# 47 expert tiles in place of 48 in a fused attention and mixture-of-experts layer

### Which function is being tuned?

```python
xn = layernorm(x)
# attention: scores = q k^T / 4 + slope * (k - q), causal, softmax, times v, out_w, out_b
# experts:
scores = sigmoid(xn @ gate_w)
_, selected = top_k(scores + expert_bias, 2)
w = scores[selected] / sum(scores[selected])
shared = silu(xn @ shared_gate_w) * (xn @ shared_up_w) @ shared_down_w
for e in range(16):
    g, u = split(xn @ experts_gate_up[e])
    routed += w_e * ((silu(g) * u) @ experts_down[e])     # w_e is 0 for tokens that did not choose e
y = x + attention(xn) + shared + routed
```

### Which lines change?

The counts add up to 4096, and rounding up adds at most 127 rows for each of 16 experts, so that at most (4096 + 16 * 127) // 128 = 47 tiles can hold rows. The table of tokens and its clearing keep 48 tiles; the load, the steps and the store of the last one are left out, and the waits count 47.

```diff
+USED = (K_TOP * T + E * (P - 1)) // P
+STORED = [len(range(u, USED, 4)) for u in range(4)]
...
-        ysd = nc.dram_tensor("sorted_outputs", [SLOTS, D], F32, kind="Internal").ap()
+        ysd = nc.dram_tensor("sorted_outputs", [USED * P, D], F32, kind="Internal").ap()
...
-            for k in range(NT - 8):
+            for k in range(USED - 7):
                 next_tile(k + 7, (k + 3) % 4)
                 store_tile(k, k % 4)
...
-            next_tile(NT - 1, 3)
-            for k in range(NT - 8, NT):
+            for k in range(USED - 7, USED):
                 store_tile(k, k % 4)
                 if k == NT - NTH + FIRST_NEG_AT:
                     store_neg(0, 0)
...
             for u in range(4):
-                pool.wait_ge(s_ys[u], NT // 4 * DMA)
+                pool.wait_ge(s_ys[u], STORED[u] * DMA)
...
-            for u in range(NTH):
-                tile_step(NT - NTH + u, u, NTH - u)
+            for k in range(NT - NTH, USED):
+                tile_step(k, k % NTH, USED - k)
...
-                    for stored in s_ys:
-                        act.wait_ge(stored, NT // 4 * DMA)
+                    for stored, n in zip(s_ys, STORED):
+                        act.wait_ge(stored, n * DMA)
...
-                    tile_step(k + u, u % 4, NTH - u if last else NT, None if first and u < 4 else stored)
+                    if not (last and k + u >= USED):
+                        tile_step(k + u, u % 4, USED - k - u if last else NT, None if first and u < 4 else stored)
...
-                    tile_step(k + u, u, NTH - u if last else NT, (j * (NTH // 4) + (u + 3) // 4 + 1) * DMA)
+                    if k + u < USED:
+                        tile_step(k + u, u, USED - k - u, (j * (NTH // 4) + (u + 3) // 4 + 1) * DMA)
...
-            pe.wait_ge(s_yo, NT)
+            pe.wait_ge(s_yo, USED)
```

### What did one profiled run look like?

The page is one execution under the profiler, slowest core; times in us unless marked ns, Lnnn a source line. Parts: engine busy times, 40 slices in busy tenths (PEclk is TensorE's granted clock), DMA queues, the critical chain, the costliest instruction groups (busy, mean ns, idle before and its releaser), DMA issues.

```text
span 454.3 us, 8303 instructions
## 1 busy us (share of the span) xinstructions
PE 411.5 (91%) x2805; PEld 247.3 (54%) x2805; DVE 330.2 (73%) x891; ACT 241.2 (53%) x567; POOL 180.9 (40%) x200
## 2 busy tenths in 40 slices
PE   3589898844999999997999999999999999999995
PEld 3438787733767777774445354453545435435444
DVE  3778979460467666788987989789887998853356
ACT  1642465001433334333776868678676787766740
POOL 2291477776000000001888888888500103910000
PEclk9799999885999999999999999999999999999999
DMA  8888999995799994424218448183460310001212
GB/s 267 198 347 303 341 375 329 305 256 104 164 253 231 245 227 139 124 94 145 62 49 146 95 89 159 48 159 48 75 94 3 83 20 5 0 7 49 93 36 82
DMA packets 50490, 66.41 MB, mean 146 GB/s; under 512 B 12433, under 2 KB 43285, under 8 KB 48883
## 3 DMA queue, kind: packets, MB, share of 16 engines
q1 hardware_dynamic: 45667, 55.18, 45.3%
q0 software_dynamic: 3680, 10.31, 9.1%
q10 hardware_dynamic: 1104, 0.41, 0.4%
HBM read 39.30 MB, written 27.25 MB: 146 GB/s over the span
## 4 chain that ended last, share of the span: by engine, by line
PE 69%; DVE 10%; POOL 7%; DMA 7%; issue 3%; ACT 3%; SPq 0%; POOLq 0%; DVEq 0%
PE ps L1347 15%; PE ps L1331 14%; PE ps L1317 12%; PE ps L1242 10%; POOL sorted_tokens L589 7%; PE ps L1258 5%; DMA x_in<-sorted_tokens 4%; PE ps L1334 3%; PE ps L1369 2%; PE ps L1233 2%; DVE masked L1063 2%; PE ps L1271 2%; DMA x_sb<-x 2%; PE ps L1189 2%; ACT pt L782 1%
## 5 line engine op out<-in xcount | busy, mean ns | idle before, releaser
L782 ACT ACTIVATE pt<-ps 128x512 f32<-128x512 f32 (+3 forms) x384 | 159.1, 504 | 62.0 <-PE ps L1334 47.7
L1063 DVE CUSTOM_DVE_ANT_0 masked<-ps,above_row 128x384 bf16<-128x384 f32 (+3 forms) x168 | 85.5, 526 | 8.5 <-PE ps L1317 7.2
L1066 DVE TENSOR_REDUCE mx_lo<-ps 128x1 f32<-128x512 f32 x112 | 76.9, 686 | 13.9 <-PE ps L1317 13.9
L623 POOL DMA_INDIRECT yg<-sorted_outputs,slot_i x32 | 32.4, 1014 | 111.8 <-DMA sorted_outputs<-y_out 103.5
L1347 PE MATMUL ps<-pt,vg 128*32 128x512 f32 (+3 forms) x768 | 71.9, 492 | 0.0
L1331 PE MATMUL ps<-qk 111*128 111x512 bf16 (+3 forms) x192 | 58.3, 329 | 2.7 <-ACT pt L782 1.6
L1331 PE MATMUL ps<-qs,ks 111*128 111x512 bf16 (+3 forms) x192 | 59.9, 327 | 0.0
L1317 PE MATMUL ps<-qk 108*128 108x512 bf16 (+3 forms) x192 | 58.3, 327 | 0.2 <-DVE mx_lo L1066 0.2
L1242 PE MATMUL ps<-w_gu,hx 128*128 x192 | 53.1, 401 | 1.5 <-issue 1.2
L1334 PE MATMUL ps<-cbf 128*128 128x128 bf16 x256 | 53.8, 219 | 0.0
L1317 PE MATMUL ps<-ks,qs 108*128 108x512 bf16 (+3 forms) x144 | 43.7, 328 | 1.7 <-DVE y_out L1022 0.5
(11 more groups left out here) (183 smaller groups left out, 690.4 us busy)
## 6 DMA issues: line engine op xcount, KB each, us to landing
sorted_tokens<-y_out SPq DMA_DIRECT2D x12, 512.0 KB, 4.9
qk_parts<-parts SPq DMA_DIRECT2D x16, 384.0 KB, 4.5
x_in<-sorted_tokens SPq DMA_DIRECT2D x48, 128.0 KB, 4.3
sorted_outputs<-y_out SPq DMA_DIRECT2D x48, 128.0 KB, 2.3
qk<-qk_parts SPq DMA_DIRECT2D x8, 384.0 KB
w_gu<-e_gu SPq DMA_DIRECT2D x1, 2816.0 KB, 13.6
x_sb<-x SPq DMA_DIRECT2D x4, 512.0 KB, 8.4
w_dn<-e_dn SPq DMA_DIRECT2D x1, 2048.0 KB, 7.8
```

Of the source, the lines that this page charges most:

```text
L623: g_.indirect_dma_start(out=yg[:, n % 4, :], out_offset=None, in_=ysd, in_offset=bass.IndirectOffsetOnAxis(ap=slot_i[:, k, t:t + 1], axis= ...
L782: sc.activation(pt[:, s % 4, j, lo:CH], bank(n % 3)[:, lo:CH], ACT.Exp).then_inc(s_exp, 1)
L1063: v.tensor_tensor_reduce(masked[:, n % 4, 0:w], src[:, 0, :], above_row[:, CH - w:], 1.0, NEG, ALU.add, ALU.max, dst).then_inc(s_mxf, 1)
L1066: v.reduce_max(dst, src, axis=AX.X).then_inc(s_mxf, 1)
```

### What were the times without the change?

| | |
|---|---|
| time, median of 3 runs | 456.98 us (456.95 to 459.09) |
| profiled execution, its own time | 456.31 us |
| its span | 454.3 us |
| TensorE busy (matmul) | 411.5 us, 91% of the span |
| VectorE, ScalarE, GpSimd busy | 330.2, 241.2, 180.9 us |
| last tile's down product | starts at 207.73 us |

### Faster or slower?

New time over old: 0.9946, so faster.

| | before | after |
|---|---|---|
| median of 22 executions each, taken side by side | 456.59 us | 455.29 us |
| lowest, highest | 452.20, 459.27 us | 449.61, 459.19 us |
| ratio after to before | | 0.9946, 95% interval 0.9920 to 0.9973 |
| the same two kernels side by side on a chip once more | 456.23 us (35) | 453.98 us (12), ratio 0.9947, interval 0.9914 to 0.9979 |
| profiled execution, its own time | 456.31 us | 451.19 us |

The kernel became faster by 0.54% by the first ratio. The ratios leave out executions more than 1.5% above the fastest of their own kernel, which in the first comparison drops six of the 22 after and two of the 22 before.

The account below looks back on a forecast made before the run. A chain through TensorE, ScalarE and VectorE was taken to pace the expert tiles, its last copy releasing attention. Attention starting at about 207.1 in place of 208.9 us, 1.8 us counted as 1.7, gave 455.3 us, range 454.5 to 456.9.

Parts of the forecast that it names:

- the last tile's place in the chain that leads to attention: End of the expert tiles: the copy of tile 47's output, ending at 208.90 us, was taken to release attention.
- The sum: Turn to attention: its start moves from 208.9 to about 207.1 us, 1.8 us sooner, of which 1.7 was counted.
- the negated maxima: VectorE, behind tile 45's copy: about 1.15 us of work still owed before tile 46's copy, at 205.5 to 206.7.
- the last copy: End of the tiles after the change: tile 46's output copy, put at 206.7 to 207.1 us, then attention starts.
- The first term: Tile 45's output copied about 0.7 us sooner, without tile 47's gate-up product (1.09 us) before its down product.
- Everything before tile 44 stays as it is: Stages ahead of tile 44: same loads, same tile steps and same cleared slots, so no change counted there.
- The attention stage keeps its length and passes the gain on: Attention, behind the tiles: unchanged length, so the 1.7 us counted reaches the kernel's end.
- The prediction's way to a slower end: Attention: scores and maxima meet gathers and loads in worse order, losing over 1.7 us, ending about 459.5; slower had chance 0.05.

### Why the prediction held in its mechanism and missed in its bounds

The forecast was 455.3 us, 1.7 us under the 456.98 us of before, from the last tile's place in the chain that leads to attention, with a chance of 0.76 for a change within 0.5% and a range of 454.5 to 456.9 us. The measured ratio is 0.9946 (interval 0.9920 to 0.9973): a little more than 0.5% faster, to which the forecast gave a chance of 0.19. Applied to the 456.59 us of before, it gives 454.1 us, below the range.

**The cause.** The kernel is faster because TensorE, ScalarE and VectorE no longer run the 48th tile's step at the end of the chain of tiles. From the output copy of tile 43, the last unchanged step, to the first product of attention (the hand-over) it took 7.00 us before and 5.34 after, 1.66 us less. With the 48th tile's load and store left out and its compute kept it took 7.04 us and the kernel 456.82 us, no faster than before (ratio 1.0009, interval 0.9973 to 1.0045); with the compute left out and the transfers kept it took 5.24 us. So the shorter hand-over is shown to come of the compute. That the kernel's time follows it is less firm: over all executions (57 before, 34 after) the mean times lie 1.65 us apart, with an interval of about 0.95 us to either side, but the kernel with the compute alone left out measured a ratio of 0.9993 (0.9957 to 1.0030), which decides nothing.

**The sum was right, by terms that were less so.** The prediction counted 1.8 us on the chain and took 1.7; 1.66 was measured. It put tile 45's output copy 0.7 us sooner, because tile 47's gate-up product (1.09 us) no longer stands in front of tile 45's down product. Measured from tile 43's copy it came 3.46 us behind (200.42 - 196.96) in place of 3.90 (205.84 - 201.94), 0.44 us sooner: with the product gone, the down product waits for ScalarE's evacuation instead. It rightly kept the negated maxima as work that VectorE still owes before the last copy; in the chain after, they fill the time from 200.85 to 201.84 us, though tile 46's down product is done only at 201.75, so they hold the copy by no more than 0.1 us. The last copy ended 5.29 us behind tile 43's; the prediction had 5.2. The first term fell 0.3 us short, and most of that was made up by the negated maxima, which took 1.0 us in place of the 1.2 us allowed for them; that the two offset each other is luck.

**The step that failed**, as far as is known, is what the prediction put at nothing on both sides of the hand-over: "Everything before tile 44 stays as it is", and "The attention stage keeps its length and passes the gain on". The instructions there are the same, but their times are not. In eight profiled executions tile 43's copy came anywhere from 196.96 to 204.54 us and attention took 245.3 to 246.7 us; the kernel after alone, profiled twice, had 196.96 and 202.10 us, and 246.7 and 245.5 us. Against that, a range of 0.8 us to the fast side of the forecast and 1.6 us to the slow side was too narrow.

Of the 1.2 us between the forecast of 455.3 and 454.1 us, 0.4 us is the base of the sum: it started from 456.98 us, the median of three executions (456.95 to 459.09), where 22 gave 456.59. The other 0.8 us is what the ratio shows beyond the 1.7 us counted, and its cause stays open. A longer attention works the other way, and tile 43's copy did not come sooner with fewer tiles: 196.96 to 204.54 us in six executions, against 198.04 and 201.94 in the two with 48 tiles computed. It may be chance: 1.66 us is 0.36%, inside the interval, and over all 22 executions of each kernel the medians lie only 1.29 us apart.

**Ahead of the hand-over.** 22 executions of before spread from 452.20 to 459.27 us, 22 of after from 449.61 to 459.19. In the eight profiled executions, of programs that are the same up to there, the first tile's first transpose started anywhere from 100.2 to 107.5 us, after a wait for the sorted tokens read back from DRAM; from it to tile 43's copy took another 95.3 to 99.5 us. The profiled execution after has tile 43's copy 4.98 us sooner than the one of before, which is most of the 5.3 us between the two spans and does not come with the change: a second profile of the same kernel had it at 202.10 us, against 201.94 before. Read without a mark inside the program, the two profiles would have credited the change with 5.3 us, three times what the hand-over gained.

**Behind it.** In the profiled execution after, attention took 246.7 us in place of 245.4, so that most of the 1.66 us was spent again there. The prediction's way to a slower end was of this kind: attention meets the gathers and the loads in a worse order and loses more than the 1.7 us. Its price of 459.5 us would have taken a loss of 4.2 us; 1.3 us was the most seen, and 0.2 us in the second profile of the same kernel. Two things vary in attention. The clock of TensorE fell to half for 3.4 us at the start of attention in that execution; the first half-group of attention (one of sixteen pieces, each with an evacuation by ScalarE at its end) then took 14.81 us from the first product to its evacuation, where the executions at full clock took 14.55 to 14.61, so the fall cost some 0.2 to 0.3 us (0.3 to 0.4 us in the kernel with 46 tiles, which took 14.94). It cost so little because VectorE's maxima pace that stretch: they started 0.24 us later behind the first product and then took 6.87 us in place of 6.85. The Trainium skill (TensorE: Matmul & The Clock Gate, "Terms") estimates the penalty as the time at the lower clock times the share of pulses withheld, which would be an estimate of 1.7 us for 3.4 us at half. Here the measurement decides, and it is less than a quarter of that.

The rest of the longer attention is lateness further on: in that execution the evacuations, counted from the first product, ran 0.25 us behind those of before at the first, 0.8 at the fourth and 1.3 from the eighth on. With the transfers of the 48th tile kept and its compute left out, the clock stayed up and attention still took 246.6 us, 1.0 us of which TensorE waited for rows of negated maxima. TensorE's waits for such rows, of 0.4 to 1.0 us, show in five of the six executions with fewer tiles computed and in neither of the two with 48; but the execution with the longest attention, 246.7 us, has none, so they are not the whole of it. Whether a shorter hand-over makes a fall of the clock more frequent is open too: the clock fell in two of the four executions with fewer tiles and no filling, in neither of the two with 48 tiles computed, and in neither of the two whose gaps were filled with spare transposes; the same kernel after, profiled a second time, kept its clock. That is too few to show it.

**What stays open** is whether the true gain is more than the 1.66 us of the hand-over (0.36%). The intervals allow 0.2 to 0.9%, and no trace shows where more would come from.

### What carries over to other kernels?

When a change acts in one stretch, measure that stretch between two marks that both programs have, in several profiled executions: here the hand-over repeated within 0.15 us while the span moved by 6 us. A tile left out at the end of a pipeline can give back less than the spacing of the tiles: here 1.66 us for the first and 1.3 for the second, where tiles 42 and 43 were copied 2.13 us apart. With the second left out, VectorE's negated maxima, hidden beside the tiles until then, held the first product of attention 0.6 us behind the last copy; look for what was hidden before subtracting. Three executions are too few to set the base and the range of a forecast of 0.4%, for a kernel whose times spread by 1.6 to 2.1%.

### What did the runs show of the hardware?

- A fall of TensorE's clock to half for 3.4 us at the start of attention cost 0.2 to 0.4 us, since VectorE paced the stretch (6.87 us with the fall, 6.85 without).
- The same steps with the same gaps on TensorE (busy 1.55 of 2 us, then 1.30 or 1.00 of 2, by where the windows lie) were followed by a half clock in one execution and by a full one in another of the same kernel.
- The read-back of scattered tokens set the start of the tiles, which moved by 7.3 us (100.2 to 107.5 us) between executions of the same instructions.
